# Router weights copied at spread-out steps, their stores on GpSimd's queue, and paired exponentials in the last head group

## The diff under test

In both feed-forwards the router weights of blocks 1 to 3 are transposed at steps 1, 4 and 7 of block 0 and not at 0, 1 and 2; ScalarE copies `c2T` at steps 2, 5 and 8 and `cT` one step later, each, where it did both at each of steps 0 to 2. SyncE stores block 0's weights alone; the other blocks' are stored by GpSimd's queue. TensorE's wait ahead of step 0 is for the comparison with the threshold and no longer for the finished weights. In the last head group of attention, from step 5 on, one exponential takes the scores of two heads (128x1024), in one of two places of two banks. `BESIDE_SCORES` is 4 and was 3.

```diff
+        TRANSPOSE_AT, SPREAD_COPY = (1, 4, 7), (2, 5, 8)
...
-            for b in range(NB):
-                sp.wait_ge(s_cT, b + 1)
-                sp.dma_start(c_scratch[b], cT[:, b * BLK:(b + 1) * BLK]).then_inc(s_c_stored, 16)
-            sp.wait_ge(s_c_stored, 16 * NB)
-            sp.sem_inc(s_c_all[0], 16)
+            sp.wait_ge(s_cT, 1)
+            sp.dma_start(c_scratch[0], cT[:, 0:BLK]).then_inc(s_c_all[0], 16)
+            sp.wait_ge(s_c_all[0], 16)
...
+                if u == 0:
+                    sp.wait_ge(s_c_stored, 16 * (NB - 1))
...
+            def store_weights():
+                for b in range(1, NB):
+                    pool.wait_ge(s_cT, b + 1)
+                    pool.dma_start(c_scratch[b], cT[:, b * BLK:(b + 1) * BLK]).then_inc(s_c_stored, 16)
+
             if not first:
+                store_weights()
                 for b in range(NB - 1):
                     store(pool, b, s_out)
...
                 for c, m in AFTER_ROUTING:
                     split_low(c, m)
+                store_weights()
...
                 if isinstance(b, int) and b == 0:
-                    if u + 1 < NB:
-                        copy_c2T(u + 1)
-                        copy_cT(u + 1)
-                    if u == TURN - 1:
-                        act.wait_ge(s_c_stored, 16 * NB)
+                    if u in SPREAD_COPY:
+                        copy_c2T(SPREAD_COPY.index(u) + 1)
+                    if u - 1 in SPREAD_COPY:
+                        copy_cT(SPREAD_COPY.index(u - 1) + 1)
                 elif u == 1:
+                    act.wait_ge(s_c_stored, 16 * (NB - 1))
                     copy_acc(b - 1)
...
-                ch.link(nc.vector.tensor_tensor(eq[:, ts, :], LOGIT[part][:, ts, :], thr, ALU.is_equal))
+                nc.vector.tensor_tensor(eq[:, ts, :], LOGIT[part][:, ts, :], thr, ALU.is_equal).then_inc(s_compared, 1)
+                dve.wait_ge(s_compared, part + 1)
...
                 if isinstance(b, int) and (b, u) == (0, 0):
-                    pe.wait_ge(s_c2, len(PARTS))
+                    pe.wait_ge(s_compared, len(PARTS))
...
-                if isinstance(b, int) and b == 0 and u + 1 < NB:
-                    transpose_weights(u + 1)
+                if isinstance(b, int) and b == 0 and u in TRANSPOSE_AT:
+                    transpose_weights(TRANSPOSE_AT.index(u) + 1)
...
-                if u == 3:
-                    if isinstance(b, int) and b == 0:
-                        pe.wait_ge(s_c2T, NB)
-                    else:
-                        transpose_y(b - 1)
+                if u == 3 and not (isinstance(b, int) and b == 0):
+                    transpose_y(b - 1)
...
+    PAIRED_FROM = 5
...
-    BEFORE_SCORES, BESIDE_SCORES = 4, 3
+    BEFORE_SCORES, BESIDE_SCORES = 4, 4
...
+        def paired(G, s):
+
+            return isinstance(G, int) and G == NGR - 1 and s >= PAIRED_FROM
+
+        def score_pair(pair):
+
+            return ring[:, LAST_ACC] if pair == 0 else st_ps[:, 0:2]
...
+                    if paired(G, s):
+                        for pair in range(PAIRS):
+                            act.wait_ge(s_st, score_unit(G, s, 2 * pair + 1) + 1)
+                            act.wait_ge(s_pv, 2 * (T - DEEP + 1))
+                            nc.scalar.activation(probs[:, 2 * (T % DEEP) + pair, :].rearrange("p (n c) -> p n c", c=BLK),
+                                                 score_pair(pair), ACT.Exp, scale=SCALE).then_inc(s_exp, 2)
+                        continue
...
-                wait(pe, s_exp, n - SCORES + 1)
+                bank = st_ps[:, n % SCORES, :]
+                if paired(G, s):
+                    bank = score_pair(head // 2)[:, head % 2, :]
+                    if (s, head) == (PAIRED_FROM, 0):
+                        pe.wait_ge(s_o, G)
+                    elif head % 2 == 0:
+                        pe.wait_ge(s_exp, n - 2)
+                else:
+                    wait(pe, s_exp, n - SCORES + 1)
```

More of the change, by code:

```diff
@@ L196, in ffn_phase @@
             s_out, s_out_last = sem("out"), sem("out_last")
-            s_at, s_rd, s_o = sem("acc_transposed"), sem("rden"), sem("o")
+            s_at, s_o = sem("acc_transposed"), sem("o")
             s_ot, s_oc, s_pr = sem("oT"), sem("oT_copied"), sem("projected")
@@ L210, in ffn_phase @@
         s_yt, s_xn = sem("y_transposed"), sem("x_new")
+        s_compared = sem("compared_with_threshold")
         s_lt, s_ltc, s_init = sem("logits_T"), sem("logits_T_copied"), sem("init")
@@ L1296, in scores @@
                 g, n = k % NG, score_unit(G, s, head)
-                wait(pe, s_exp, n - SCORES + 1)
+                bank = st_ps[:, n % SCORES, :]
[7 more added lines that the diff above has]
+                    wait(pe, s_exp, n - SCORES + 1)
                 rows = slice(QUAD * head, QUAD * (head + 1))
-                nc.tensor.matmul(st_ps[:, n % SCORES, :], kr[rows, g, s * P:(s + 1) * P],
+                nc.tensor.matmul(bank, kr[rows, g, s * P:(s + 1) * P],
                                  qm[g][rows, :], start=True, stop=True).then_inc(s_st, 1)
```

## What the kernel has to compute

```python
x = x + 0.5 * _L0_ffn_ref(_layernorm(x), router_w, router_b, w1, b1, w2, b2)
x = x + _L0_attn_ref(_layernorm(x), wq, wk, wv, wo_w, wo_b)      # 16 heads of 8, softmax over 2048 keys, RoPE
x = x + 0.5 * _L0_ffn_ref(_layernorm(x), router_w, router_b, w1, b1, w2, b2)

# _L0_ffn_ref: E = 16 experts, K = 4, inner width 256
logits = hidden_states @ router_w + router_b
topw, topi = jax.lax.top_k(jax.nn.softmax(logits), K)
topw = topw / jnp.sum(topw, axis=-1, keepdims=True)
c = combine.reshape(b * s, E)                 # topw at the chosen experts, 0 elsewhere
for each expert: acc = acc + (gelu(x @ w1e + b1e) @ w2e + b2e) * ce[:, None]
```

## The kernel as it stood

| what | value |
|---|---|
| median of three runs | 1115.46 us (1114.84 to 1115.65) |
| the profiled execution, its span | 1116.16 us, 1114.2 us |
| TensorE busy | 1080.0 us (97%) |
| VectorE busy | 1004.5 us (90%) |
| ScalarE busy | 927.2 us (83%) |
| exponentials of attention, L1105, 128x512 | 1024 of them, mean 597 ns |
| granted TensorE clock, mean of the span | 0.997 |
| granted clock 910 to 920 us, 920 to 930 us | 0.85, 0.81 |

### One profiled run, no edit

How to read it: one execution, slowest core, us unless ns; L and a number is a source line. 1 busy time by engine, 2 the same in 40 slices (tenths; PEclk the granted TensorE clock), 3 DMA queues, 4 the chain that set the end, 5 groups by cost and what they waited for, 6 DMA issues and landing times. The chain is left out here.

```text
span 1114.2 us, 23027 instructions
## 1 busy us (share of the span) xinstructions
PE 1080.0 (97%) x8302; PEld 598.5 (54%) x8302; DVE 1004.5 (90%) x1408; ACT 927.2 (83%) x1664; POOL 49.2 (4%) x37
## 2 busy tenths in 40 slices
PE   8899999999999999999999999999999979999998
PEld 4587777855444344443434443444334447787876
DVE  6699898989999999999999999999995477898987
ACT  5788888842699999999999999999999767888886
POOL 5200000025100000000000000000000000000000
PEclk9999999999999999999999999999999999999999
DMA  8133322467100000000000000000000002233231
GB/s 216 39 92 93 92 87 85 142 210 256 39 12 1 11 11 11 1 11 11 11 1 11 11 11 1 12 11 1 1 2 1 1 2 64 93 103 95 94 99 53
DMA packets 38046, 58.51 MB, mean 53 GB/s; under 512 B 3808, under 2 KB 13152, under 8 KB 37920
## 3 DMA queue, kind: packets, MB, share of 16 engines
q1 hardware_dynamic: 37040, 56.05, 16.5%
q0 software_dynamic: 240, 0.79, 0.2%
q10 hardware_dynamic: 672, 0.42, 0.1%
HBM read 49.64 MB, written 9.70 MB: 53 GB/s over the span
## 5 line engine op out<-in xcount | busy, mean ns | idle before, releaser
L1121 DVE TENSOR_REDUCE at_mpart<-at_ring_ps 128x2 f32<-128x1024 f32 x512 | 582.5, 1217 | 6.6 <-PE at_ring_ps L1275 5.0
L1105 ACT ACTIVATE stage<-at_st_ps 128x512 f32<-128x512 f32 x1024 | 546.4, 597 | 42.0 <-PE at_st_ps L1299 25.6
L1299 PE MATMUL at_st_ps<-qm,kr 32*128 32x512 f32 x1024 | 323.7, 495 | 0.0
L1309 PE MATMUL at_acc_ps<-stage,at_v 128*9 128x256 f32 x4096 | 316.7, 381 | 6.4 <-ACT at_acc_s L1039 6.4
L1299 PEld LDWEIGHTS at_st_ps<-qm,kr 32*128 32x128 f32 x1024 | 159.0, 181 | 209.6 <-ACT stage L1105 145.9
L1275 PE MATMUL at_ring_ps<-kr,qm 32*128 32x512 f32 x1024 | 255.4, 495 | 1.6 <-DVE at_mpart L1121 1.6
L390 ACT ACTIVATE f_g<-f_mid_ps,b 128x512 f32<-128x512 f32 x256 | 177.0, 692 | 57.3 <-PE f_mid_ps L703 57.1
L558 DVE TENSOR_TENSOR f_gc<-f_g,f_c_all 128x512 f32<-128x512 f32 x236 | 163.3, 692 | 30.5 <-ACT f_g L390 15.2
L569 DVE TENSOR_TENSOR f_gl<-f_gc,f_gh 128x512 fp32r<-128x512 f32 x256 | 176.7, 690 | 0.3
L405 ACT CAST f_gh<-f_gc 128x512 fp32r<-128x512 f32 x256 | 156.4, 611 | 1.3 <-DVE f_gc L558 1.3
L1309 PEld LDWEIGHTS at_acc_ps<-stage,at_v 128*9 128x9 f32 x4096 | 61.3, 88 | 132.5 <-issue 70.9
(11 more groups left out here) (195 smaller groups left out, 583.5 us busy)
## 6 DMA issues: line engine op xcount, KB each, us to landing
f_c_all<-c_scratch SPq DMA_DIRECT2D x118, 256.0 KB, 3.1
stage<-in_w SPq DMA_DIRECT2D x8, 512.0 KB, 8.2
kr<-k_scratch SPq DMA_DIRECT2D x16, 256.0 KB, 4.0
qm<-q_scratch SPq DMA_DIRECT2D x16, 256.0 KB, 2.6
stage<-in_rope SPq DMA_DIRECT2D x4, 512.0 KB, 7.9
k_scratch<-stage SPq DMA_DIRECT2D x6, 256.0 KB, 3.0
q_scratch<-at_by_gpsimd_hi SPq DMA_DIRECT2D x6, 256.0 KB, 2.5
x_tok<-in_x SPq DMA_DIRECT2D x4, 256.0 KB, 6.1
```

The costliest lines, as they stand in the source:

```text
L1105: nc.scalar.activation(probs[:, 2 * (T % DEEP) + head // 2, head % 2 * BLK:(head % 2 + 1) * BLK], st_ps[:, n % SCORES, :], ACT.Exp, scale= ...
L1121: nc.vector.tensor_reduce(part[:, 2 * pair:2 * pair + 2, t, c], ring[:, bank], AX_X, ALU.max).then_inc(s_red, 1)
L1299: nc.tensor.matmul(st_ps[:, n % SCORES, :], kr[rows, g, s * P:(s + 1) * P], qm[g][rows, :], start=True, stop=True).then_inc(s_st, 1)
L1309: mm = nc.tensor.matmul(acc[QUAD * h:QUAD * h + VW, at:at + HALF], v[:, s, g * HG + h, :], probs[:, 2 * ((G * STEPS + s) % DEEP) + h // 2, ...
```

## Forecast, written ahead of the run

In three short stretches the order of the work, not an engine's throughput, was taken to set the pace: 1115.5 - 2.0 - 2.5 - 1.5 + 0.2 = 1109.7 us, range 1106.5 to 1113.3.

## On the chip

New time over old: 0.9975, so close to no change.

| what | before | after |
|---|---|---|
| median of 13 runs each | 1115.46 us (1114.67 to 1116.05) | 1112.44 us (1111.67 to 1114.33) |
| ratio, 95% interval | 1 | 0.9975 (0.9967 to 0.9983) |
| profiled execution, its span | 1116.16 us, 1114.2 us | 1112.44 us, 1110.4 us |
| half-clock stretches in the trace, before the last product | 917.04 to 923.86 us | 41.28 to 44.70 us, 911.68 to 915.09 us |

The change takes 3.0 us off, 0.27%. The forecast was 1109.7 us, 5.8 us less than before.

A forecast was written before the change was run, and what follows sets the result against it.

The forecast's parts named there:

- The held ScalarE in the first feed-forward: First feed-forward, block 0, steps 0 to 3: ScalarE stands 2.01 us for transposed weights; unheld, third group about 2.2 us earlier.
- net: 2.0 us less: First feed-forward: third group about 2.2 us earlier, a little given back by ScalarE's copies, leaving 2.0 us less.
- A little comes back: First feed-forward: six ScalarE copies, 0.59 us each, sit on steps where ScalarE nearly keeps TensorE's pace; net 2.0 us.
- The second feed-forward: Unit 3's earlier products and ScalarE's stall give about 3 us, less what the low clock stretches: 2.5 us less.
- The two terms: Second feed-forward: unit 3's products following the spreads, 1.5 us, and the same ScalarE stall as the first; together about 3 us.
- The last head group: Attention's last head group: paired exponentials of about 0.97 us save some 0.1 us each; 1.5 us over eleven steps.
- the forecast's cap: Last head group: TensorE's own work, about 1 us a half step, caps the gain at 1.5 us over eleven steps.
- The fourth unread product: One more product whose result nothing reads, `BESIDE_SCORES` 4 and not 3: costs 0.2 us.
- GpSimd's stores with steps of slack: Stores of the other blocks' weights by GpSimd's queue have over a dozen steps of slack; no cost in the sum.

The follow-up runs named there:

- the first experiments: Four on one chip (before 1115.33 us): before with the feed-forward part in first or second feed-forward alone, or pairs alone; after with seven more unread products: 1115.68, 1112.88, 1115.05, 1111.89 us.

## Afterwards

### Why the prediction was right in direction and wrong in size

The kernel was forecast 5.8 us faster and became 3.0 us faster, 1115.46 to 1112.44 us. The main cause of the missing half is the first feed-forward: forecast 2.0 us shorter, it gained nothing, because a stretch of 3.42 us in which TensorE's clock was halved took back 1.6 us, and transposes and copies at later steps another 1.2 us, of the 2.4 us gained by the fifth product group (step 4). With the feed-forward part of the change in the first feed-forward alone, the kernel took 1115.68 us against 1115.33 us for before on the same chip.

- **The held ScalarE in the first feed-forward (forecast: transposes at steps 1, 4 and 7 no longer hold ScalarE, and the third product group comes 2.2 us earlier).** Its size was right, but only at full clock; ScalarE was still held, 2.30 us for the transposes of step 1, but behind unit 3's gelu, where it cost less. With TensorE's wait ahead of the first group filled by seven products whose result nothing reads (unread products), the third group came 2.19 us earlier against unit 3's products than before. In the change as it is it came 0.61 us earlier, as a half-clock stretch of 3.42 us lay over the second and third groups. The step that failed is the term "net: 2.0 us less": it moved the transposes without asking what TensorE does in their place, and had nothing in it for the clock. They had stood ahead of a wait for VectorE's low part, which was 1.64 us and became 2.11 us, and the half clock began 0.9 us behind it. Measured in the traces, the first feed-forward took 0.3 us more and not 2.0 us less; at full clock it would have been 1.27 us less. The Trainium skill's page "TensorE: Matmul & The Clock Gate", section "HAM oscillation — how this bites in real kernels", ties such falls to idle gaps of TensorE; the waits of its example are DMA waits of 3 to 5 us. The runs agree in kind, with a wait of 2.11 us: filling it took the stretch out of the trace, and three of eight runs had a mean clock of 0.999 and took 1110.8 us, where of 28 runs with that wait not filled none had more than 0.998. In the other five, at 0.996 or 0.998, that stretch or another remained; why isn't shown.
- **"A little comes back" from the copies (forecast 0.2 us, 2.2 less 2.0).** It was 1.2 us: with the clock full the gain was 2.44 us at the group of step 4 and 1.27 us at that of step 10. The transposes at step 7 are 0.44 us of that, which before had stood beside TensorE's waits. The rest, up to 0.65 us, is a stall at step 10: copies at steps 8 and 9 leave ScalarE late, the gate of step 11 stands ahead of the low part of step 10 in VectorE's order, and TensorE waits for the latter. With the copies at steps 2 to 7 that stall was gone, though 0.4 us came back at step 8 (after with this one change took 1111.72 us).
- **The second feed-forward (forecast 2.5 us less).** The sum was right: with the feed-forward part of the change there alone the kernel took 1112.88 us against 1115.33 us, 2.45 us less, and the traces at full clock differ by 2.24 us. The two terms were of other sizes than forecast: letting unit 3's products wait for the comparison only gives 0.95 us by traces (31.22 against 32.17 us; that change alone took 1114.21 us against 1115.65 us for before), not 1.5 us, as the first group waits for VectorE in any case; the spread transposes and copies give the other 1.3 us.
- **The last head group (forecast 1.5 us less).** It became 1.95 us shorter, 0.18 us a step, not 0.14. The pair took 1.02 us and not 0.97 us, but a pair started each 0.98 us, and TensorE's half steps, which had been 0.98 and 1.19 us by turns, became 0.98 us where nothing else stood between them. So the forecast's cap of about 1 us a half step was right. The Trainium skill's page "VectorE: DVE Perf Modes", section "The TRN2 errata — SBUF-src ops pay a fixed extra latency per instruction", gives ScalarE from PSUM 172 cycles and one per element at 1.2 GHz, which makes estimates of 570 and 997 ns; the traces have 597 ns and 1.02 us, so the slope agrees and both are some 25 ns higher. Alone, the pairs left the kernel at 1115.05 us against 1115.33 us: in the trace the shorter group came with half clock for 6.8 us at the start of the second feed-forward, which costs 1.6 us there, and none of ten runs had a mean clock above 0.998, against 17 of 29 of before at 1.0.
- **The fourth unread product (forecast 0.2 us more).** It cost 0.9 us, by the traces: `BESIDE_SCORES` is used four times, three of them at attention's start, where a half step went from 1.33 to 1.56 us, and each use adds 0.23 us to TensorE, which sets the pace there. The forecast priced one use.
- **GpSimd's stores with steps of slack: right.** The lag of after's trace behind that of before, 1.03 us at step 10 of the first feed-forward, is the same within 0.05 us at the end of the first feed-forward, so the loads of blocks 1 to 3 held nothing up.

Summed by the traces, with before's second feed-forward taken at full clock, 0.28 (first feed-forward) + 0.9 - 1.95 - 2.24 = -3.0 us, which is what the runs gave. That they meet so closely is in part luck, as the runs of before mix both clocks: on the chip of the first experiments those at full clock took 1114.98 us, and all together 1115.33 us. The two traces differ by 3.8 us, because that of before began 0.75 us sooner ahead of all changes and had half clock in its second feed-forward, worth 1.6 us (the same work took 25.14 us there and 23.54 us at full clock), and after's own stretch there lay in TensorE's waits at no cost (20.17 us from unit 2's products to the group of step 4, as with no half clock at all, 20.16 us).

### What to carry to other kernels

Work that stands in an engine's wait can be free there and cost its full time elsewhere (a set of transposes at step 7 took 0.44 us of TensorE's time); before moving it, look at what the wait becomes, and count the clock in it. Where a trace of before has a half-clock stretch in the stage that is changed, find the stage at full clock in another trace, or part of the difference will be credited to the change. Count how often a constant is used, not how often it is written.

### What the runs showed of the hardware

The half clock is not fixed to a kernel. Of the 43 runs of before beside the experiments 25 had a mean granted clock of 1.0 and 18 of 0.997 or 0.998; of ten runs with the change in the first feed-forward alone none was above 0.998, and of ten with the moved wait alone eight were at 1.0. On the first of the two chips, runs of before at 1.0 took 1114.98 us (the median of 17), those at 0.997 and 0.998 took 1115.99 us (4) and 1117.07 us (8). The Trainium skill's page "TensorE: Matmul & The Clock Gate", section "What's actually happening", calls the number of products at the low clock from a kernel's start run-variable; here it is a stretch in the middle of the kernel that some runs have and others don't. What such a stretch costs depends on where it lies: 6.82 us of it cost 1.6 us at the start of the second feed-forward, 3.42 us of it cost 1.6 us in the first, and another of 3.41 us nothing, as it lay in TensorE's waits. And a subtraction of VectorE that takes 0.69 us elsewhere took 1.98 us at 38.32 us, in before too, with a GpSimd instruction of 2.37 us beside it; that they hold each other up is inferred from the overlap, and no run took it apart.
